# Three attention layers run as one program of 24 rounds

### What does this kernel compute?

```python
# L0x and L1x: k and v from ctx_1024, q from layernorm(x)
qh = (q @ Wq.T + bq).reshape(N, L, h, d)
kh = (k @ Wk.T + bk).reshape(N, L, h, d)
vh = (v @ Wv.T + bv).reshape(N, L, h, d)
energy = jnp.einsum('nqhd,nkhd->nhqk', qh, kh)
attn = jax.nn.softmax(energy / math.sqrt(d), axis=-1)
out = jnp.einsum('nhql,nlhd->nhqd', attn, vh)
return out.transpose(0, 2, 1, 3).reshape(N, L, E) @ Wo.T + bo

# L0f: q, k and v all from layernorm(x), and the output is scaled per token
q_scaled = (q / norm(q) + query_embedding) * softplus(temperature)
h = softmax(q_scaled @ k.T / sqrt(hd)) @ v
out = h * gates(h)          # softmax gates over 15 + 2 columns, the best 3 of 15
return out @ Wp.T + bp

# order of the layers
x = x + L0x(layernorm(x), ctx); x = x + L0f(layernorm(x)); x = x + L1x(layernorm(x), ctx)
x = x + L1f(...); x = x + L2x(...); x = x + L2f(...); x = x + L3x(...); x = x + L3f(...)
```

### What does the change do?

The three phases become one program over 24 items (layer, sequence): L0x items 0 to 7, L0f 8 to 15, L1x 16 to 23, so that rounds −2 to 24 run once. A round's steps are put together from the table of each item that has something due in it, so that the rounds around a layer's end hold fills of both kinds; where two fall in one step, the second waits for the first. There are two sets of weights, one for the cross layers and one for the mixture layer; L0f's set is loaded at the start, L1x's into the cross set after L0x's last output. Counts of semaphores run over all 24 items, or over the items of a kind. On SyncE a round now stores the query parts first, then reads the key stack, loads the next context, and reads the query stack. In the first rounds VectorE splits both k and q of item 0 (GpSimd did k before), and the constant key rows are written in round −1, step 16, instead of round −2, step 31.

```diff
 class Item:
+        self.there = 0 <= number < ITEMS          # ITEMS = 24
+        self.layer, self.seq = number // SEQS, number % SEQS
+        self.cross = self.layer != 1
+        self.kind = "cross" if self.cross else "mixture"
+        self.of_kind = self.seq + (SEQS if self.layer == 2 else 0)
...
+        weights = {"cross": {k: ph.sb(f"{k}_cross", shape, F32) for k, shape in shapes.items()},
+                   "mixture": {k: ph.sb(f"{k}_mixture", shape, F32) for k, shape in (shapes | more).items()}}
...
+        qsq = qf[:].rearrange("p c (a d) -> p (c a) d", d=HD)
...
         def due(q, n):
-            return [(q.plus(shift(w, c)), w, c) for m, w, c in turns if m == n and q.plus(shift(w, c)).there]
+            near = [q.plus(k) for k in (-1, 0, 1, 2)]
+            return [(x, w, c) for x in near if x.there for m, w, c in TURNS[x.kind]
+                    if m == n and q.number + shift(w, c) == x.number]
...
         def _(sp):
-            if cross:
-                context(Nth(0))
-            for dst, key in ((wk, "wk"), (wq, "wq"), ...
+            context(Item(0))
+            load_weights("L0x", "cross")
+            for b in range(1, SEQS):
+                load_sequence(sp, T, G, b)
+            load_weights("L0f", "mixture")
...
             def steps(q):
                 nxt, ahead = q.plus(1), q.plus(2)
                 if nxt.there:
+                    sp.wait_ge(q_split, nxt.count(1, 1))
+                    parts_to_scratch(1, qparts, q_out)
+                    sp.wait_ge(k_out, nxt.count(16, 16))
+                    if nxt.number >= 2:
+                        sp.wait_ge(score_ps, nxt.plus(-2).count(STEPS, STEPS))
                     stacked(nxt, 0, k_part, kstack)
-                    parts_to_scratch(nxt, 1, q_split, qparts)
+                if ahead.there and ahead.cross and ahead.later:
+                    if nxt.cross:
+                        sp.wait_ge(taken["v"], nxt.count(2, 2))
+                    context(ahead)
+                if nxt.there:
+                    sp.wait_ge(q_out, nxt.count(16, 16))
                     stacked(nxt, 1, q_part, qstack)
-                if cross and nxt.there and ahead.there:
-                    sp.wait_ge(taken["v"], nxt.count(2, 2))
-                    context(ahead)
+                if q.number == SEQS + 1:
+                    sp.wait_ge(taken["y"], Item(SEQS - 1).count(2, 2))
+                    load_weights("L1x", "cross")
                 if ahead.there:
+                    sp.wait_ge(k_split, ahead.count(1, 1))
                     if nxt.there:
                         sp.wait_ge(stack_in, nxt.count(192, 192))
-                    parts_to_scratch(ahead, 0, k_split, kparts)
+                    parts_to_scratch(0, kparts, k_out)
...
         def _(dve):
+            def first_split(here, whole, parts, step, done):
+                dve.wait_ge(here, 2)
+                V.tensor_copy(parts[:, 0], whole[:]).then_inc(step, 1)
...
+                    if q.number == -1 and n == 16:
+                        own_key_rows(V.tensor_copy, kstack[0]).then_inc(even_own_ready, 1)
...
-                    if not ahead.later and q_at <= n < q_at + 4:
-                        queries_split(ahead, n - q_at)
-                    if not ahead.later and n == STEPS - 1:
-                        own_key_rows(V.tensor_copy, kstack[0]).then_inc(even_own_ready, 1)
+                    if not ahead.later and n == k_at["cross"]:
+                        first_split(taken["k"], kf, kparts, k_step, k_split)
+                    if not ahead.later and n == q_at["cross"]:
+                        first_split(taken["q"], qf, qparts, q_step, q_split)
...
         def _(pe):
                 for n in range(STEPS):
-                    for mine, w, c in due(q, n):
-                        last = occupant(q, n)
+                    for k, (mine, w, c) in enumerate(due(q, n)):
+                        last = due(q, n)[k - 1] if k else occupant(q, n)
                         if last is not None:
                             theirs, what, part = last
-                            pe.wait_ge(taken[what], theirs.count(kinds[what], part + 1))
+                            pe.wait_ge(taken[what], number(theirs, what, part))
                         fill(mine, w, c)
...
 PHASES = [
-    (softmax_attention, "L0x", "cross"),
-    (softmax_attention, "L0f", "mixture"),
-    (softmax_attention, "L1x", "cross"),
+    (softmax_attentions, "L0x", ""),
```

More of the change, by code:

```diff
@@ L71, in sem, with own @@
         return self.sems[-1]
-class Nth:
+LAYERS = ("L0x", "L0f", "L1x")
+ITEMS = len(LAYERS) * SEQS
+class Item:
     def __init__(self, number):
         self.number, self.parity, self.later = number, number % 2, number > 0
-        self.there = 0 <= number < SEQS
+        self.there = 0 <= number < ITEMS
[3 more added lines that the diff above has]
+        self.of_kind = self.seq + (SEQS if self.layer == 2 else 0)
     def count(self, per, n):
         return self.number * per + n
+    def own(self, per, n):
+        return self.of_kind * per + n
     def plus(self, k):
-        return Nth(self.number + k)
+        return Item(self.number + k)
     def rows(self, x_sb, t, n):
-        return x_sb[:, self.count(TILES, t):self.count(TILES, t) + n, :]
+        return x_sb[:, self.seq * TILES + t:self.seq * TILES + t + n, :]
 STEPS = 32
 def rounds(steps):
-    for number in range(-2, SEQS + 1):
-        steps(Nth(number))
+    for number in range(-2, ITEMS + 1):
+        steps(Item(number))
 TURNS = {
@@ L130, in shift, with softmax_attentions @@
     return 0
-def softmax_attention(nc, T, G, name, kind):
-    cross = kind == "cross"
+def softmax_attentions(nc, T, G, name, kind):
     q_part, k_part = part_terms()
@@ L146, in softmax_attention @@
     LEAD = 12
-    turns = TURNS[kind]
     x_sb, ident, identb, own_rows = G["x"], G["ident"], G["identb"], G["own"]
     with Phase(nc, name) as ph:
[L150 to L157, removed]
+        shapes = {"wk": [P, C, D], "wq": [P, C, D], "bqk": [P, 2, C], "wv": [P, C, D], "bv": [P, D], "bo": [P, D],
+                  "wo": [P, C, D]}
+        more = {"bq": [P, D], "qe": [P, C], "temp": [P, C], "wgate": [P, C, 17], "bgate": [P, TILES, 17]}
+        weights = {"cross": {k: ph.sb(f"{k}_cross", shape, F32) for k, shape in shapes.items()},
+                   "mixture": {k: ph.sb(f"{k}_mixture", shape, F32) for k, shape in (shapes | more).items()}}
+        bq, qe, temp, wgate, bgate = [weights["mixture"][k] for k in more]
+        kv_in = ph.sb("kv_in", [P, C, S], F32)
         stats = ph.sb("stats", [P, TILES, 6], F32)
@@ L212, in softmax_attention @@
         ps_t = ph.ps("ps_t", [P, S], F32)
-        weights_in, context_in = ph.sem("weights_in"), ph.sem("context_in")
+        weights_in = {layer: ph.sem(f"{layer}_weights_in") for layer in LAYERS}
+        context_in = ph.sem("context_in")
         vpad_ones, even_own_ready, odd_own_ready = (ph.sem("vpad_ones"), ph.sem("even_own_ready"),
@@ L226, in softmax_attention @@
         rden_ready = ph.sem("rden_ready")
[L227 to L230, removed]
+        sp_step, sq_ready, qlen_ready = ph.sem("sp_step"), ph.sem("sq_ready"), ph.sem("qlen_ready")
+        rnorm_ready, qtok_ready = ph.sem("rnorm_ready"), ph.sem("qtok_ready")
+        gate_step, gexp_ready, ffo_added = ph.sem("gate_step"), ph.sem("gexp_ready"), ph.sem("ffo_added")
+        turns = TURNS["cross"] + TURNS["mixture"]
         kinds = {w: 1 + max(c for _, v, c in turns if v == w) for w in {w for _, w, _ in turns}}
@@ L255, in occupant, with number, weights_here @@
             return before[-1] if before else None
+        def number(q, w, c):
+            k = kinds[w]
+            return q.own(k, c + 1) if w in ("qT", "gates") else q.count(k, c + 1)
+        def weights_here(engine, q):
+            engine.wait_ge(weights_in[LAYERS[q.layer]], n_weights[q.kind])
         def own_key_rows(copy, stack):
@@ L265, in context, with load_weights @@
             def context(q):
-                sp.dma_start(kv_in[:], T["ctxT"][q.number]).then_inc(context_in, 16)
-            if cross:
-                context(Nth(0))
[L270 to L285, removed]
+                sp.dma_start(kv_in[:], T["ctxT"][q.seq]).then_inc(context_in, 16)
+            def load_weights(layer, kind):
+                for key in weights[kind]:
+                    sp.dma_start(weights[kind][key][:], T[layer][key]).then_inc(weights_in[layer], 16)
+            context(Item(0))
[3 more added lines that the diff above has]
+            load_weights("L0f", "mixture")
             def stacked(q, here, part_of, stack):
-                if q.number >= 2:
-                    sp.wait_ge(score_ps, q.plus(-2).count(STEPS, STEPS))
                 for r, part in enumerate(part_of):
@@ L328, in bias, with split @@
                 xs = q.rows(x_sb, 0, TILES)
-                nc.gpsimd.tensor_tensor(xs, xs, bo[:].unsqueeze(1).broadcast_to([P, TILES, D]),
```

(130 more changed lines are left out.)

109 lines of the change are left out of this document (50 added, 59 removed).

### What did one profiled run look like?

How to read it: one execution, slowest core, us unless ns; L and a number is a source line. 1 busy time by engine, 2 the same in 40 slices (tenths; PEclk the granted TensorE clock), 3 DMA queues, 4 the chain that set the end, 5 groups by cost and what they waited for, 6 DMA issues and landing times. The chain is left out here.

```text
span 5020.2 us, 68134 instructions
## 1 busy us (share of the span) xinstructions
PE 4446.9 (89%) x23970; PEld 2427.7 (48%) x23970; DVE 3204.5 (64%) x7640; ACT 2447.9 (49%) x5507; POOL 895.9 (18%) x560
## 2 busy tenths in 40 slices
PE   5999959999779997677757699999999999899998
PEld 2333323434223332224534466666666666555555
DVE  4777737777557775776867566666677667443433
ACT  2666626666536665222123267677767777211111
POOL 2332044452132220331124300000000000000000
PEclk8999969999889998667978899999999999999999
DMA  7455235535055651000020010010111000100001
GB/s 128 65 73 78 39 54 72 69 54 68 25 80 78 84 73 26 0 0 30 17 85 0 15 33 29 29 33 26 31 33 33 26 31 24 56 0 0 0 0 34
DMA packets 182087, 204.70 MB, mean 41 GB/s; under 512 B 43689, under 2 KB 164521, under 8 KB 180018
## 3 DMA queue, kind: packets, MB, share of 16 engines
q1 hardware_dynamic: 181810, 201.10, 22.5%
HBM read 140.28 MB, written 60.78 MB: 40 GB/s over the span
## 5 line engine op out<-in xcount | busy, mean ns | idle before, releaser
L2387 ACT ACTIVATE L3x_pexp<-L3x_ps,L3x_nmax 128x77 f32<-128x77 f32 (+2 forms) x1536 | 600.3, 433 | 0.0
L2269 DVE TENSOR_REDUCE L3x_nmax<-L3x_ps 128x2 f32<-128x154 f32 (+2 forms) x768 | 346.2, 506 | 240.3 <-PE L3x_ps L2500 237.9
L436 DVE TENSOR_REDUCE L1x_maxes<-L1x_ps_max 128x1 f32<-128x512 f32 x512 | 328.5, 684 | 121.7 <-PE L1x_ps_max L691 120.5
L436 DVE TENSOR_REDUCE L0x_maxes<-L0x_ps_max 128x1 f32<-128x512 f32 x512 | 328.3, 684 | 121.5 <-PE L0x_ps_max L691 120.2
L2395 ACT COPY L3x_pT<-L3x_ps 128x512 f32<-128x512 f32 x512 | 275.0, 593 | 226.6 <-PE L3x_ps L2508 226.2
L436 DVE TENSOR_REDUCE L0f_maxes<-L0f_ps_max 128x1 f32<-128x512 f32 x512 | 328.9, 684 | 73.2 <-PE L0f_ps_max L691 71.5
L2285 DVE TENSOR_SCALAR L3x_pexp<-L3x_pexp,L3x_rsum 128x77 f32<-128x77 f32 (+2 forms) x1536 | 357.6, 305 | 6.8
L2387 ACT ACTIVATION_READ_ACCUMULATOR L3x_pexp<-L3x_ps,L3x_nmax 128x1 f32 x1536 | 360.3, 235 | 0.0
L1908 ACT ACTIVATE L3f_act_g<-L3f_ps_gu 128x512 f32<-128x512 f32 x128 | 76.4, 597 | 564.8 <-PE L3f_ps_gu L1953 564.8
L613 ACT ACTIVATE L0f_probs<-L0f_ps_sc 128x1024 f32<-128x1024 f32 x256 | 259.2, 1025 | 170.2 <-PE L0f_ps_sc L680 168.4
L1852 DVE TENSOR_TENSOR L3f_h<-L3f_act_g,L3f_ps_gu 128x512 f32<-128x512 f32 x128 | 88.0, 687 | 386.7 <-ACT L3f_act_g L1908 385.5
(11 more groups left out here) (455 smaller groups left out, 8830.7 us busy)
## 6 DMA issues: line engine op xcount, KB each, us to landing
rel_scratch<-L3x_rel_e SPq DMA_DIRECT2D x32, 408.0 KB, 2.4
L3x_rel_d<-prob_scratch SPq DMA_DIRECT2D x32, 408.0 KB, 3.1
L0x_kstack<-parts_scratch SPq DMA_DIRECT2D x48, 256.0 KB, 9.0
L0x_qstack<-parts_scratch SPq DMA_DIRECT2D x48, 256.0 KB, 9.5
L0f_kstack<-parts_scratch SPq DMA_DIRECT2D x48, 256.0 KB, 9.1
L0f_qstack<-parts_scratch SPq DMA_DIRECT2D x48, 256.0 KB, 9.2
L1x_kstack<-parts_scratch SPq DMA_DIRECT2D x48, 256.0 KB, 9.1
L1x_qstack<-parts_scratch SPq DMA_DIRECT2D x48, 256.0 KB, 9.4
```

What stands on the lines that cost most here:

```text
L436: V.tensor_reduce(maxes[:, t, head:head + 1], ps_max[:, unit % 2, :], AX.X, ALU.max).then_inc(max_taken, 1)
L2269: i = V.tensor_reduce(nmax[:, n % 4, s], ps[:, bank:bank + 2, a:b], AX.X, ALU.max, negate=True)
L2387: i = nc.scalar.activation(pexp[:, n % 4, e, a:b], ps[:, SB + 2 * (n % 2) + e, a:b], ACT.Exp, bias=nmax[:, n % 4, s, e:e + 1], accum_out=s ...
```

### How fast was the old version?

| what | value |
|---|---|
| time, median of 3 runs | 5023.1 us (5016.35 to 5032.33) |
| profiled execution, time | 5022.0 us |
| profiled execution, span | 5020.2 us |
| TensorE (PE) busy | 4446.9 us, 89% |
| VectorE (DVE) busy | 3204.5 us, 64% |
| ScalarE (ACT) busy | 2447.9 us, 49% |
| GpSimd (POOL) busy | 895.9 us, 18% |
| PE busy by 25 us stretches, 600 to 800 us | 23.6, 19.8, 10.8, 11.5, 10.9, 10.7, 22.1, 24.1 us |
| granted TensorE clock in the same stretches | 1.00, 0.82, 0.57, 0.66, 0.59, 0.73, 0.59, 1.00 |

### Faster or slower?

New time over old: 0.9674, so faster.

The changed kernel takes 4858.8 us (4857.6 to 4859.3) against 5020.1 us before in the runs beside it: ratio 0.9674, 95% interval 0.9657 to 0.9692. That is 161 us less where 180 were forecast, and inside the forecast range.

A forecast was written before the change was run, and what follows sets the result against it. TensorE was taken to bound the kernel inside a layer, and nothing for long between layers. Seams, start and mixed rounds summed as 5023 − 182 − 10 + 12 = 4843 us, range 4815 to 4872.

The forecast's parts named there:

- the two seams between the three programs: Between L0x, L0f and L1x: lone tails and two preparing rounds cost 182.3 us, all on the path, which the change removes.
- Rounds kept their lengths: Inside the layers: steady rounds taken as unchanged, 70.4 us in cross layers and 74.1 us in the mixture layer.
- the start: First rounds: earlier context load and own rows no longer before the first values give 10 of TensorE's 19.4 us wait.
- the strongest way to a slower kernel: New load order: stacks land late by some 9 us in each of 24 rounds, time about 5050 us; chance of slower 0.02.
- the rounds that hold fills of both kinds: Four rounds where cross and mixture meet: about 20 second fills wait about 0.8 us each, costing 10 to 15 us.
- the layers after L1x are unchanged: Layers behind L1x, from L1f on: taken as unchanged, with no term in the sum.

### Why was the prediction right, and where it was off?

**The main cause was the one forecast: the two seams between the three programs.** A seam was a tail in which the last sequence is finished alone and two rounds that only prepare, with TensorE busy for 11 of 25 us on average at a granted clock of 0.57 to 0.74. The forecast took 16 steady rounds from the time that L0f and L1x took together and called the remaining 182.3 us the price of the seams. Rounds kept their lengths (70.37 and 74.13 us after, 70.37 and 74.14 before), so the subtraction held. With the seam before L1x put back, the kernel took 4919.4 us, 60.6 us more than without, and its attentions ended 66.8 us later.

**L1f, the layer behind the attentions, begins 177.5 us earlier, and this is what it is made of.** Against 182.3 us for the seams stand 18.6 us in the rounds where the layers meet; the start gave 11.6 us more and the tail 2.3: 182.3 − 18.6 + 11.6 + 2.3 = 177.6. The sum closes by construction, since 18.6 is what is left over the steady rounds. Most of the tail's gain is the eight matmuls of the last output, 3.63 us before and 1.99 after. The forecast had 180 here, and that it came so near is in part luck: the rounds where the layers meet cost 6.6 us more than the 12 in its sum, the start gave 1.6 us more, and the tail 2.3 us that it did not have.

**The start was sized rightly (10 us forecast, 11.6 measured).** The forecast's reason was that the second sequence's context is loaded earlier and that the constant key rows no longer stand before the first values. TensorE's wait for that context went from 19.4 to 10.3 us, and the one for the first values from 12.2 to 4.3. With the order of loads and splits of before put back in the merged program, the rounds come 6.4 us later and are as long as before, so the order works in the first rounds alone and explains 6.4 of the 11.6 us; the rest was not isolated. What the forecast named as the strongest way to a slower kernel, stacks that land after the step that needs them in each round, did not occur.

**The term that was mis-sized is the rounds that hold fills of both kinds: 10 to 15 us forecast, 18.6 measured, and the second fills that it counted are less than half of that.** The forecast counted about 20 second fills (two tables use the shared bank in the same step, and the second waits for the first) at 0.8 us. The tables have 11, and their waits come to 8.3 us in all (2.6 and 1.6 where L0f begins, 3.1 and 1.0 where it ends). What it did not see is that where L0f begins GpSimd's split of keys and queries runs beside both of the operations with which VectorE negates the maxima, where a steady round has it beside one: from a median of 0.18 us each they go to 2.06 and 1.82, TensorE waits 2.4 us in each of three rounds, and in the 5 us behind it its mean granted clock is 0.66, so part of it ran at 1.2 GHz. With all three layers run as one kind the meeting cost nothing; with the tables of steps set so that no step holds two fills, it cost 2.1 us and the kernel took 4824.5 us. There the three rounds in which L0f begins lost 14.1 us together and the three in which it ends, which have second fills but no double hold, 6.4 us; steady rounds got shorter by 0.2 and 1.0 us as well.

**The step that failed is "the layers after L1x are unchanged".** They lost 13.8 us, 8.4 in L1f and 5.4 behind it, nearly all of the 16 us between the forecast 4843 and the measured 4858.8 us. L1f's code is the same. It lasted 303 to 306 us in three of the six kernels traced and 310 to 312 us in the other three. Of the two merged kernels that differ only in the order of loads, stores and first rounds, one took 311.5 and the other 305.6 us, so it isn't the new tiles. The difference arises in one place, 60 to 100 us into L1f: up to there the six kernels are alike (TensorE busy for 27.6 to 28.3 us, granted clock 0.50 to 0.52), and in these 40 us the clock is 0.67 to 0.70 in the three short ones and 0.54 to 0.58 in the long ones. Here are the changed kernel and then the one with the old order (PE, PEld, DVE, ACT, POOL busy, clock, DMA, GB/s), 60 to 100 us into L1f:

```profile
1873.70:1913.70 40.00, 30.13 (x111) 11.90 (x112) 25.73 (x45) 9.05 (x9) 12.95 (x7) 0.54 0.00 0
```

```profile
1882.10:1922.10 40.00, 23.19 (x111) 10.15 (x112) 31.84 (x55) 9.16 (x9) 13.22 (x8) 0.67 0.00 0
```

The same 111 matmuls take 30.13 us in one and 23.19 us in the other, 6.9 us more where the whole of L1f takes 5.9 us more. What decides which level a kernel gets there was not isolated. Of the 5.4 us behind L1f, 3.5 are in L3x, in matmul time at the same mean clock (1414.6 us before, 1418.1 after); that stays open.

### What carries over to other kernels?

Where layers are alike, price the seam first: the layers' time less rounds times the steady round is what one continuous program can give back, and it holds as long as the steady rounds keep their length. Then look at the rounds in which two kinds meet: lay their tables side by side for steps that both use, and see which engine's work is shifted onto another's there. Code that isn't touched can still take some us more or less, up to 8.4 us in one layer here, so a term below that is not worth arguing from the total alone.

### What did the runs show of the hardware?

A small VectorE operation beside a GpSimd operation shows the block as its own duration and not as idle time: 0.18 us became 2.06 (one input, bf16 out) and 1.82 us (two inputs in SBUF), ending with the GpSimd operation. The Trainium skill says in "SBUF — State Buffer", section "Who interferes with whom", that a VectorE instruction with two SBUF inputs contends with a GpSimd instruction that reads SBUF, that one in a 2-port mode contends with GpSimd too, and that the loser is held for the whole instruction of the other. This trace agrees for the operation with two inputs, 1.82 us against 0.18; the one with one input was held as well, 2.06 us, and whether it ran in a 2-port mode the trace does not show.

L1f's code took 303 to 312 us from kernel to kernel. In one stretch of 40 us of it the mean granted clock was 0.67 to 0.70 in the short ones and 0.54 to 0.58 in the long ones, a mix of the two levels 1.2 and 2.4 GHz; over the whole of L1f the mean does not tell them apart (0.61 in the changed kernel and 0.61 in the one with the old order). Whether the level belongs to a kernel or to a single execution is not shown, since each was traced only once: the four times of the changed kernel lie within 1.7 us, but those of the old order within 8.5 and those of the kernel before within 16.
